# Expert tiles that begin on the counts of 12 of 16 images, with those images combined between the last 26 tiles

### Which function is being tuned?

```
probs = softmax(xt @ Wr + br); top_p, top_idx = top_k(probs, 2)
weights = top_p / sum(top_p)
h = gelu((xn * ln_g[e] + ln_b[e]) @ W1[e] + b1[e])      # 128 -> 512, 8 experts
y = h @ W2[e] + b2[e]                                    # 512 -> 128
out = weights[0] * y[top_idx[0]] + weights[1] * y[top_idx[1]]
```

### What was edited?

- The bias products of w1, the scaling of w1 and the addition to b1 move from behind the image turns to their start: TensorE's turn 1, ScalarE's and VectorE's turn 2.
- When the ranks of 12 images are known, VectorE counts the full tiles of each expert (two conversions ahead of its turn 16) and, behind turn 16, makes the table of the first 88 tiles out of full ones alone (`early_tiles`). SP loads their rows once these 12 images are scattered.
- The image turns end earlier on each engine (TensorE after turn 16, VectorE 17, ScalarE and GpSimd 18); what is left of images 14 and 15 is written out between the first eight tiles. Those eight use one bank for the down product, so that the others stay free for the image work.
- When all 16 images are counted, VectorE makes the table of the 47 late tiles, in two pieces between tiles 6, 7 and 8 (`find_late`, `place_late`): first what is left of the 12 images, then the rest. The tails are zeroed between the loads of tiles 31 and 32.
- `down_weights` goes: TensorE reads the expert's number itself and takes w2 from where all experts' weights lie; `y_out` takes b2 likewise.
- The result buffers `YS` become 8 (they were 2). Three sets of y buffers lie outside the tiles' buffers, so that from tile 109 on each tile is followed by one half of an image of the first 12: scaling on ScalarE, addition on VectorE, store every second tile. SP mixes the loads of y and of rows. Behind the last tile four images are left.
- GpSimd's scatters of images 14 and 15 stand between write-backs, one token tile (two DMAs) for four expert tiles.

```diff
-Y_RING = 4
+Y_BUFS = 5
+SEEN = 12
+EARLY = SEEN * TILES - EXPERTS
+LATE = FFN_TILES - EARLY
+MIX_FROM = SEEN * TILES + EXPERTS + 5
+HELD = 3
...
-        YS = [tiles(cut(SLOTS), SUB) for _ in range(2)]
+        YS = [tiles(cut(SLOTS), SUB) for _ in range(RING)]
...
+        def y_bank(t, q):
+            return 1 if isinstance(t, int) and t < RING else q % 2
...
+            sp.wait_ge(tab_ready, 1)
+            sp.wait_ge(t_l0, 2 * IMAGES)
+            for p in range(2):
+                sp.wait_ge(xs_done[p], 16 * 2 * TILES * SEEN // 2)
+            for t in range(RING):
+                load_slots(at(t))
+            tile_rounds(sp, load_slots, 1, PAD_ROUND)
...
+            for q in range(RING):
+                sp.wait_ge(y_done[q], 16 * SUB * (SEEN + 1 - (q == RING - 1)))
+            load_y(0)
+            load_y(1)
+            for t in range(first, FFN_TILES):
+                load_slots(at(t))
+                n = (t - first) // 2 + 2
+                if (t - first) % 2 and n < SEEN:
+                    load_y(n)
...
+            def before(i):
+                if i == 3:
+                    pe.wait_ge(b1_ready, 1)
+                if i == 1:
+                    pe.wait_ge(ffn_in, 48)
+                    for e in range(EXPERTS):
+                        for c in range(CHUNKS):
+                            k = e * CHUNKS + c
+                            last = mm(PC[:, k:k + 1], w1_all[:, e, c * P:(c + 1) * P], W["ln_bT"][:, e:e + 1])
+                    last.then_inc(lnb_psum, 1)
+            turns(pe, turn_body, IMAGES + 1, before)
...
             def down(t, r, q):
                 p = q % 2
+                e = pe.value_load(e_tab[0:1, ds(t, 1)], min_val=0, max_val=EXPERTS - 1)
                 pe.wait_ge(h_ready, CHUNKS * (t + 1))
-                pe.wait_ge(w2_ready, t + 1)
-                if some(t - 1):
+                if isinstance(t, int) and 0 < t < RING:
+                    pe.wait_ge(y_ready, t)
+                elif some(t - 1):
                     pe.wait_ge(y_ready, t - 1)
+                y = PY[y_bank(t, q)]
                 for j in range(SUB):
                     for c in range(CHUNKS):
-                        last = mm(PY[p][:, j * P:(j + 1) * P], H[p][:, c, j * P:(j + 1) * P], W2C[p][:, c, :],
+                        last = mm(y[:, j * P:(j + 1) * P], H[p][:, c, j * P:(j + 1) * P],
+                                  w2_all[:, ds(e, 1), c * P:(c + 1) * P].rearrange("p o d -> p (o d)"),
                                   start=(c == 0), stop=(c == CHUNKS - 1))
...
+            c_router(*before_last)
+            pe.wait_ge(tab_ready, 1)
+            rows_in(*at(0)(0))
+            b_output(*last_image)
+            c_ranks(*before_last)
+            rows_in(*at(1)(0))
+            up(*at(0)(0))
+            for t in range(3):
+                tile(at(t))
+            c_transpose(0)(*last_image)
+            rows_in(*at(5)(0))
+            up(*at(4)(0))
+            c_transpose(1)(*last_image)
+            down(*at(3)(0))
+            c_router(*last_image)
+            for t in range(4, 6):
+                tile(at(t))
+            c_ranks(*last_image)
...
+            for t in range(first, FFN_TILES):
+                tile(at(t))
+                k = t - MIX_FROM
+                if 0 <= k < 2 * SEEN:
+                    weigh_first(k // 2, k % 2)
+                if 2 < k < 2 * SEEN and k % 2 == 1:
+                    store((k - 3) // 2)
+            store(SEEN - 1)
+            c_weight_exp(*last_image)
...
+            def before(i):
+                if i == 2:
+                    dv.wait_ge(lnb_psum, 1)
+                    v.tensor_tensor(W["b1"], W["b1"], PC[:, 0:EXPERTS * CHUNKS], ALU.add).then_inc(b1_ready, 1)
+                if i == SEEN + 4:
+                    dv.wait_ge(pos_ready, SEEN)
+                    rows_of_experts()
+                    count_tiles(-0.498, fits[:, :])
+                    count_tiles(0.498, start[:, EXPERTS:2 * EXPERTS])
+            def after(i):
+                if i == SEEN + 4:
+                    early_tiles()
+            turns(dv, turn_body, IMAGES + 2, before, after)
...
+            c_router(*before_last)
+            dv.wait_ge(w1_scaled, 1)
+            for t in range(2):
+                up_weights(*at(t)(0))
+            b_output(*last_image)
+            c_norm(*last_image)
+            c_ranks(*before_last)
+            tile(at(0))
+            c_norm_shift(*last_image)
+            tile(at(1))
+            c_weights(*before_last)
+            for t in range(2, 4):
+                tile(at(t))
+            up_weights(*at(6)(0))
+            c_router(*last_image)
+            y_out(*at(4)(0))
+            tile(at(5))
+            c_ranks(*last_image)
+            v.tensor_copy(tail_tab[:, :], base[:, :])
+            tile(at(6))
+            find_late()
+            tile(at(7))
+            place_late()
...
+            for t in range(first, FFN_TILES):
+                tile(at(t))
+                k = t - MIX_FROM
+                if 0 <= k < 2 * SEEN:
+                    combine(k // 2, k % 2)
+            c_weights(*last_image)
+            for n in range(SEEN, IMAGES):
+                for half in range(2):
+                    combine(n, half)
...
+            for r in range(SCATTER_ROUNDS):
+                for half in range(2):
+                    k = 2 * r + half
+                    scatter_rows(k % TILES)(*image(IMAGES - 2 + k // TILES))
+                    for t in range(RING * r + half * RING // 2, RING * r + (half + 1) * RING // 2):
+                        write_back(at(t))
```

More of the change, by code:

```diff
@@ L256, in build, with turns @@
         LOOP0 = (LAGS + 1) // 2
-        def turns(eng, body):
+        def turns(eng, body, until, before=None, after=None):
             def images(h, p):
@@ L274, in turns, with image, at, ahead @@
                     body(images(h, p))
-            for i in range(IMAGES, IMAGES + LAGS):
+            for i in range(IMAGES, until):
+                if before:
+                    before(i)
                 body(images(i // 2, i % 2))
-        def tile_turns(eng, body):
+                if after:
+                    after(i)
+        def image(n):
+            return n, n // 2, n % 2
+        def at(t):
+            def ahead(k):
+                return None if t + k >= FFN_TILES else (t + k, (t + k) // RING, (t + k) % RING)
+            return ahead
+        def tile_rounds(eng, body, first, end):
             def round_of(r):
@@ L651, in tile @@
                 down(*ahead(0))
-            tile_turns(pe, tile)
+            before_last, last_image = image(IMAGES - 2), image(IMAGES - 1)
+            b_key_value(1)(*last_image)
+            c_transpose(0)(*before_last)
+            b_query_turned(*last_image)
+            b_kv_sums(*last_image)
+            c_transpose(1)(*before_last)
+            b_key_norm(*last_image)
+            b_kv_out(*last_image)
+            c_router(*before_last)
[16 more added lines that the diff above has]
+            c_ranks(*last_image)
+            for t in range(6, RING):
+                tile(at(t))
+            pe.wait_ge(rk_sb, IMAGES)
+            tile_rounds(pe, tile, 1, ROUNDS)
         @block.scalar
@@ L1271, in _ @@
-            then(v.tensor_copy(cum[:, :], ntl[:, :]))
-            for e in range(1, EXPERTS):
-                then(v.tensor_tensor(cum[:, e:e + 1], cum[:, e:e + 1], cum[:, e - 1:e], ALU.add))
-            then(v.tensor_tensor(behind[:, :, :], bc(C["tile_no"], EXPERTS, 2), bc(cum[:, :], FFN_TILES, 1), ALU.is_ge))
-            then(v.tensor_tensor(behind_n[:, :, :], behind[:, :, :], bc(ntl[:, :], FFN_TILES, 1), ALU.mult))
-            v.tensor_reduce(e_of[:, :], behind[:, :, :], AX.X, ALU.add)
@@ L1328, in tile @@
                 y_out(*ahead(0))
-                if ahead(2):
-                    down_weights(*ahead(2))
-            tile_turns(dv, tile)
-            def combine(n, r, q):
-                dv.wait_ge(y1_scaled, n + 1)
+            before_last, last_image = image(IMAGES - 2), image(IMAGES - 1)
+            c_weights(*image(IMAGES - 3))
+            b_kv_out(*last_image)
+            c_router(*before_last)
+            dv.wait_ge(w1_scaled, 1)
+            for t in range(2):
+                up_weights(*at(t)(0))
@@ L1351, in _ @@
-            dv.wait_ge(out_st[q], 16 * (IMAGES // Y_RING - 1))
-            for half in range(2):
-                part = slice(half * HALF, (half + 1) * HALF)
-                a, b = n * POS + half * HALF * P, n * POS + (half + 1) * HALF * P
-                dv.wait_ge(y1_scaled, n + 1 + half)
                 v.tensor_tensor(OT[q][:, part, :].rearrange("p t c -> p (t c)"),
@@ L1365, in _ @@
                 last.then_inc(o_ready, 1)
+            first = (MIX_FROM - 1) // RING * RING
+            tile_rounds(dv, tile, 1, first // RING)
+            for t in range(first, FFN_TILES):
+                tile(at(t))
+                k = t - MIX_FROM
+                if 0 <= k < 2 * SEEN:
```

(5 more changed lines are left out.)

348 lines of the change are left out of this document (193 added, 155 removed).

### Where does the old version spend its time?

How to read it: one execution, slowest core, us unless ns; L and a number is a source line. 1 busy time by engine, 2 the same in 40 slices (tenths; PEclk the granted TensorE clock), 3 DMA queues, 4 the chain that set the end, 5 groups by cost and what they waited for, 6 DMA issues and landing times.

```text
span 1255.0 us, 26550 instructions
## 1 busy us (share of the span) xinstructions
PE 1043.5 (83%) x6730; PEld 910.1 (73%) x6730; DVE 729.0 (58%) x2793; ACT 726.4 (58%) x2141; POOL 662.5 (53%) x612
## 2 busy tenths in 40 slices
PE   4588898889888988887664999999999999999700
PEld 2467777777676777775563999999999999999600
DVE  5357887867777777876441444444444444444388
ACT  1256777766676766775414555555555555555375
POOL 0012476767666666776673555555555555555400
PEclk9699999988899999999856999999999999999955
DMA  7000121112211211111113222222222222222199
GB/s 277 33 35 34 47 70 57 48 56 68 67 57 60 66 40 52 52 35 35 35 47 97 70 74 65 74 70 71 73 65 74 67 73 68 68 72 68 54 402 375
DMA packets 50452, 102.17 MB, mean 81 GB/s; under 512 B 12460, under 2 KB 30902, under 8 KB 50128
## 3 DMA queue, kind: packets, MB, share of 16 engines
q1 hardware_dynamic: 31104, 58.95, 14.4%
q0 software_dynamic: 16832, 34.12, 8.1%
q10 hardware_dynamic: 2448, 8.39, 1.6%
HBM read 57.72 MB, written 44.60 MB: 82 GB/s over the span
## 4 chain that ended last, share of the span: by engine, by line
PE 62%; issue 11%; DVE 9%; POOL 8%; ACT 4%; DMA 2%; DVEq 0%; POOLq 0%; SPq 0%; ACTq 0%
PE psum L380 58%; POOL slots_dram L1416 6%; PE psum L383 4%; ACT arena L660 4%; DMA arena<-y_dram 2%; DVE arena L1344 2%; POOL arena L1377 1%; DVE arena L1051 1%; DVE arena L1080 1%; DVE arena L1339 1%; DVE arena L1011 1%; DVE arena L1056 0%; DVE arena L1111 0%; DVE arena L1024 0%; ACT xn L660 0%
## 5 line engine op out<-in xcount | busy, mean ns | idle before, releaser
L380 PE MATMUL psum<-arena 128*128 128x128 f32 (+2 forms) x4264 | 659.3, 306 | 13.4 <-DVE arena L1025 8.4
L380 PEld LDWEIGHTS psum<-arena 128*128 128x128 f32 x4264 | 603.5, 195 | 53.5 <-DVE arena L1025 11.5
L660 ACT ACTIVATE arena<-psum 128x128 f32<-128x128 f32 (+4 forms) x647 | 273.0, 455 | 401.9 <-PE psum L383 285.7
L1459 POOL DMA_INDIRECT y_dram<-arena x270 | 271.2, 1005 | 244.4 <-DVE arena L1319 185.0
L1416 POOL DMA_INDIRECT slots_dram<-xn,pos x256 | 258.1, 1008 | 78.5 <-issue 78.2
L660 ACT ACTIVATE arena<-psum,arena 128x256 f32<-128x256 f32 x540 | 237.8, 475 | 3.8 <-PE psum L380 2.1
L1377 POOL TENSOR_TENSOR arena<-arena,m_half 128x1 f32<-128x1 f32 (+2 forms) x48 | 96.2, 2004 | 126.5 <-DVE arena L999 93.8
L1319 DVE TENSOR_TENSOR arena<-psum,arena 128x256 f32<-128x256 f32 x135 | 57.3, 425 | 156.5 <-PE psum L380 156.5
L1299 DVE COPY arena<-w_all 128x512 f32 x135 | 73.9, 547 | 92.1 <-ACT arena L660 76.4
L383 PE MATMUL psum<-cst,arena 128*128 128x128 f32 x526 | 90.1, 279 | 41.1 <-ACT arena L660 23.9
L380 PE MATMUL psum<-wkc,arena 128*128 128x256 f32 (+1 forms) x512 | 111.8, 352 | 0.0
(11 more groups left out here) (144 smaller groups left out, 976.4 us busy)
## 6 DMA issues: line engine op xcount, KB each, us to landing
arena<-slots_dram SPq DMA_DIRECT2D x135, 132.0 KB, 2.1
arena<-y_dram SPq DMA_DIRECT2D x30, 512.0 KB, 8.9
arena<-in_x SPq DMA_DIRECT2D x16, 512.0 KB, 4.4
t_all<-in_xt SPq DMA_DIRECT2D x16, 512.0 KB, 4.9
out_dram<-arena ACTq DMA_DIRECT2D x15, 512.0 KB, 6.6
y_dram<-arena POOLq DMA_INDIRECT x270, 2.4
w_all<-in_w SPq DMA_DIRECT2D x2, 2048.0 KB, 13.6
slots_dram<-xn,pos POOLq DMA_INDIRECT x256
```

What stands on the lines that cost most here:

```text
L380: return nc.tensor.matmul(o, lhsT, rhs, start=start, stop=stop)
L660: return nc.scalar.activation(o, i, f, **kw)
L1459: g.indirect_dma_start(y_dram, bass.IndirectOffsetOnAxis(ap=XS[q][:, j, P:P + 1].bitcast(U32), axis=0), YS[q % 2][:, j, :], None, bounds_c ...
```

### How long did it take before?

| | us |
|---|---|
| median of 3 runs | 1263.22 |
| lowest and highest run | 1258.55, 1264.32 |
| the profiled execution's own time | 1256.86 |
| its span, first to last instruction | 1255.0 |
| TensorE busy in the span | 1043.5 |
| expert tiles, from 678 to 1183 | 505 |
| combination, from 1189 to the end | 66 |

### Did it help?

Change in run time: -5.6%.

The changed kernel takes 1193.66 us (median of 4 runs, 1193.21 to 1194.45), the one before 1263.77 us (4 runs, 1258.55 to 1268.02): ratio 0.9442, 95% interval 0.9413 to 0.9472.

The account below looks back on a forecast made before the run. TensorE was taken to bound the 135 tiles at 3.73 us each, with a hole ahead and a DMA-bound end. 11 - 25 + 4 - 44 = -54 us from 1255.0 gave 1201, then 1203, forecast 1205 us, range 1188 to 1220.

Parts of the forecast that it names:

- 2 added for the median: Whole time: 2 us added to 1203, as the median of before, 1263.22, lies 6 us above the profiled execution.
- Fill: TensorE's turn 1: the 64 one-column bias products moved there delay every later turn, +11 us, ends 5 and 12.
- Early table: VectorE around turn 16: counts and table of 88 tiles start turn 17 8 us late, moving image 14's router end.
- First ten tiles: Tiles 0 to 9 among the work of images 14 and 15: tile 9 ends at 691.5 instead of 716.7, -25 us.
- Tiles 10 to 108: TensorE's register read and w2 addresses cost 0 in these tiles; ends 0 and 190 us over 135 tiles.
- a lead of 2.4 us: TensorE's queue runs 2.4 us ahead of the down products, which covers 0.6 us for the register load with checks.
- Mix: Tiles 109 to 132, each with half an image: just fits, +4 us for start and late copies, ends 0 and 20.
- End: Behind the last product: four images left, 27.5 us instead of 71.8, so -44 us, ends -46 and -38.
- (1): TensorE's queue becomes the bound; all 135 tiles grow by 0.3 to 1 us, at 0.5 us 1272 us; chance 0.10.
- (2): First ten tiles run at 1.2 GHz throughout: -25 becomes +7, 1237 us; chance 0.13.
- (3): Mix is bound by ScalarE or VectorE: +20 instead of +4, 1221 us; chance 0.08.
- (4): VectorE's two-input operations in the mix wait out GpSimd's scatters: 24 tiles cost 8 us more, 1213 us; chance 0.05.

Follow-up runs that it names:

- The five reads: Changed kernel with TensorE reading the expert's number into a register five times per tile in place of once: 1350.28 us, tiles 10 to 108 of 4.9 us on average.
- three reads: Changed kernel with three reads of the expert's number per tile in place of one: tiles 10 to 108 at 3.736 us, the run 19.7 us longer.

### Why was the prediction right, and where not?

The forecast was 1205 us, with a range of 1188 to 1220 of its own; measured are 1193.66, 11 below, inside it. That it came so near is partly luck, as errors of both signs cancel: some 10 us were missing (7.8 in the image turns, 2.0 ahead of image 14's router), and some 21 were too many (10.0 in the first tiles, 2.2 in the time of before, 4 in the mix, 2.9 in the fill, 2 added for the median). By its terms, on the spans:

- **Fill, +11 (5 to 12):** 8.1 in the profiled execution, 10.7 in the second, 10.7 on average, up to 13.4. The step and its size were right (64 products, 9.33 to 13.65 us long, and nothing gives them back); the upper end was too low.
- **A term that was missing, +7.8:** the image turns behind the fill. I took them as unchanged, and they are in their instructions; what changed is the clock's share, 58 us at 0.50 for 41, 0.45 x 17 = 7.7. The changed kernel itself had 58.0 in one execution and 47.8 in the other, so much of it is the execution's. The kernel before was profiled once, in an execution 6.9 us below its median, so the 7.8 may for the most part be that execution's; whether a part goes with the change stays open. A spread of some 5 to 8 us belonged into the working, and no row of the one profile could show it.
- **Early table, 8 us on the path:** 7.7 us of VectorE, 8.74 us of TensorE's waiting, 8.4 back when it was moved. Right; from image 13's output to the end of image 14's router it is 10.0 us in all.
- **First ten tiles, 68 us from image 14's router to the end of tile 9:** 58.1 (641.35 to 699.45). This is the step that failed most. The waits were over-sized: 14 us of them and 4 for the clock, where TensorE paused 60 - 53.8 = 6.2 us from 640 to 700, 5.6 of it behind the late table. VectorE's list was over-sized too: it was busy 34.5 of these 60 us, and I had counted 45. That the small steps of images 14 and 15 fit into VectorE's waits for down products is how I read this; no run tests it by itself. The time of before was wrong as well: of the 125 steps that I counted back, the last is only 1.8 us long, so tile 9 ended at 718.9 and not at 716.7. Together with fill and clock tile 9 stands 19.4 us earlier where -25 + 11 = -14 was forecast. Of the gain of the start 24.0 us are shown to be the order of the lists.
- **Tiles 10 to 108, 0:** 3.73 us each, right, but my reason was not the one that decides, so this was luck in part. I argued with a lead of 2.4 us. The five reads show that a lead does not last; what keeps the tiles at 3.73 us is that the queue's work per tile, some 2.2 us, is less than that; with three reads, which nearly fill it, the tiles still keep to it.
- **Mix, +4 (0 to 20):** 0. Tiles 108 to 133 take 93.07 us in both. I counted 3.6 us of ScalarE in a tile of 3.73; packed it is 2.85, as the 2.12 us that I took for gelu and copy are busy time of loosely spaced operations and shrink to 1.69.
- **End, -44:** -44.0, and 27.8 us behind the last output for 27.5 (the terms add up to 27.7). Right.

The rivals: (1) TensorE's queue is not the bound: it is at work some 2.2 us per tile. Two more reads fit into tiles 10 to 108, but not into the mix; four fit into neither. (2) The first ten tiles do not run at 1.2 GHz: the clock is 0.91 or more from 640 us, and 0.69 to 0.74 ahead of that. (3) ScalarE has 0.88 us left in the mix, and doubling its scalings makes it the bound. (4) That VectorE is held by GpSimd does not show. The groups of VectorE and GpSimd in the mix, and the same operation behind the last tile (out<-in, count, busy us, mean ns):

```profile
L1517 DVE TENSOR_TENSOR arena<-arena,t_all 128x512 f32<-128x512 f32 x22 | 15.0, 682 | 0.0
...
L1635 POOL DMA_INDIRECT y_dram<-arena x44 | 45.1, 1024 | 37.0 <-DVE arena L1475 21.0 <-issue 16.0
```
```profile
L1517 DVE TENSOR_TENSOR arena<-arena,t_all 128x512 f32<-128x512 f32 x8 | 5.5, 684 | 9.5 <-ACT arena L756 9.5
```

The addition takes 682 ns beside scatters and 684 without (the scaling and addition behind it 357 and 346), and VectorE does not idle ahead of it (0.0 us). The Trainium skill (SBUF — State Buffer, "Who interferes with whom") gives the shared pair of ports to whoever issues first, and infers of `tensor_tensor` that it takes only the read side of the pair, while the generation of descriptors needs the write side. The durations of this mix agree with the second; a wait by the first does not show in them.

### What carries over to other kernels?

Work that is moved out of a hole where it was hidden has a price where it goes, and can be cut to fit the waits there: the three blocks of this change cost 25 us more as blocks than in pieces. The busy time of an engine that waits between its operations is more than its work: what room it has shows when it is filled. An engine's queue is weighed against the period by the sum of what it does per tile, and not by how far it runs ahead. And one profile of the kernel before gives one draw of the clock: where a stage at mixed clock is long, hold a second execution beside the first before a few us are given a cause.

### What was not expected of the hardware?

- A register read on TensorE's queue, with its check, takes 0.65 us when reads follow one another (load 0.30, register operation 0.15, assertion 0.02, gaps). In tiles 10 to 108 it is free with three reads (3.5 us of the queue in 3.73) and not with five (4.8).
- Nearly equal instructions, in 14 executions, spent 41 to 65 us at half the clock between images 0 and 13, and the time went with it, 0.45 us per us; what picks the stretches was not tried.
- A ScalarE scaling of 128x128 takes 0.39 us on the mean in the mix (0.49 with eight of them per tile), but the next starts 0.29 us behind it (four in 1.16 us). Busy time of loosely spaced operations, 3.24 us of a tile, hid that its work is 2.85.
